# Attention over 50 key tiles: every half of a V product one score slot later, the accumulator's copy one key tile later

### What is the reference?

```python
q = (xn @ q_w + q_b).reshape(B, T, H, dh)        # T = 1024, H = 16, dh = 8
k = (xfn @ k_w + k_b).reshape(B, N, H, dh)       # N = 6404
v = (xfn @ v_w + v_b).reshape(B, N, H, dh)
att = jnp.einsum('bthd,bnhd->btnh', q, k) / np.float32(np.sqrt(dh))
w = jax.nn.softmax(att, axis=2)
y = jnp.einsum('btnh,bnhd->bthd', w, v).reshape(B, T, D)
...
x = x + xattn(layernorm(x), ctx)
x = x + ffn(layernorm(x))
```

### What does the change do?

In the head loop of TensorE a half of a V product is issued one score slot later than before. Before, the two parts of pair m were issued in slots 2m+2 and 2m+3, now in slots 2m+3 and 2m+4. In both versions the first pair of a head has both its parts in one slot, before in slot 3, now in slot 4; the parts that are left from the head before take slots 0 and 1 before, and slots 0, 1 and 2 now. At the end of the last head three parts are left behind the last scores, before it was two. On ScalarE the copy of the accumulator stands ahead of key tile 3 of the next head, before it was tile 2.

```diff
             def head(h, par, next_max, carried=True):
                 for j in range(NT):
-                    if carried and j == 2:
+                    if carried and j == 3:
                         take_sums(h - 1, 1 - par)
...
-                def before(k, part):
-                    if k >= 1:
-                        v_products(par, h, k - 1, part)
-                    elif carried:
-                        v_products(1 - par, h - 1, PAIRS - 1, part)
-
-                for k in range(PAIRS):
-                    scores(par, h, 2 * k)
-                    some(2 * k)
-                    if k != 1:
-                        before(k, 0)
-                    scores(par, h, 2 * k + 1)
-                    some(2 * k + 1)
-                    if k == 1:
-                        before(k, 0)
-                    before(k, 1)
+                def behind(slot):
+
+                    if slot < 3:
+                        if carried:
+                            v_products(1 - par, h - 1, PAIRS - 1 - (slot == 0), (slot + 1) % 2)
+                    elif slot == 4:
+                        for part in range(2):
+                            v_products(par, h, 0, part)
+                    elif slot > 4:
+                        v_products(par, h, (slot - 3) // 2, (slot - 3) % 2)
+
+                for slot in range(2 * PAIRS):
+                    scores(par, h, slot)
+                    some(slot)
+                    behind(slot)
                 if not next_max:
-                    for part in range(2):
-                        v_products(par, h, PAIRS - 1, part)
+                    for slot in range(2 * PAIRS, 2 * PAIRS + 3):
+                        behind(slot)
```

### Where does the old version spend its time?

How to read it: one execution, slowest core, us unless ns; L and a number is a source line. 1 busy time by engine, 2 the same in 40 slices (tenths; PEclk the granted TensorE clock), 3 DMA queues, 4 the chain that set the end, 5 groups by cost and what they waited for, 6 DMA issues and landing times.

```text
span 1155.5 us, 25261 instructions
## 1 busy us (share of the span) xinstructions
PE 1076.4 (93%) x10328; PEld 375.2 (32%) x10328; DVE 1003.6 (87%) x1096; ACT 949.8 (82%) x1750; POOL 100.5 (9%) x175
## 2 busy tenths in 40 slices
PE   3876899999999999999999999999999999998997
PEld 1432232323232323232323232323232322245455
DVE  6889999999999999999999999999999997004453
ACT  3441699999999999999999999999999999975510
POOL 4681000000000000000000000000000000000131
PEclk8897799999999999999999999999999999997999
DMA  6233005010101010101010101010101010100000
GB/s 186 90 104 91 17 17 100 25 46 17 46 18 46 17 46 18 46 18 46 17 46 18 45 18 46 18 47 17 46 18 46 19 33 2 42 1 1 1 1 19
DMA packets 42707, 43.19 MB, mean 37 GB/s; under 512 B 23051, under 2 KB 35077, under 8 KB 42463
## 3 DMA queue, kind: packets, MB, share of 16 engines
q1 hardware_dynamic: 41287, 41.10, 13.7%
q10 hardware_dynamic: 1304, 0.48, 0.3%
HBM read 32.70 MB, written 8.45 MB: 36 GB/s over the span
## 4 chain that ended last, share of the span: by engine, by line
DVE 70%; PE 19%; issue 3%; ACT 3%; POOL 3%; ACTq 1%; SPq 0%; DMA 0%; POOLq 0%; DVEq 0%
DVE space L860 67%; PE AC L1190 5%; PE PS L1177 3%; ACT probs L674 2%; PE PS L1354 2%; PE PS L1112 2%; PE PS L1310 1%; POOL space L485 1%; PE PS L1366 1%; PE PS L1376 1%; POOL space L494 1%; DVE space L793 1%; DVE bn L799 0%; POOL space L499 0%; ACTq L573 0%
## 5 line engine op out<-in xcount | busy, mean ns | idle before, releaser
L860 DVE TENSOR_REDUCE space<-PS 128x2 f32<-128x984 f32 (+1 forms) x832 | 914.1, 1179 | 13.2 <-PE PS L1112 13.1
L674 ACT ACTIVATE probs<-PS 128x512 f32<-128x512 f32 x1600 | 865.2, 597 | 51.3 <-PE PS L1177 39.3
L1190 PE MATMUL AC<-probs,v_head 128*32 128x256 f32 x6400 | 508.5, 391 | 2.1 <-ACT probs L674 0.6
L1112 PE MATMUL PS<-k_op,q_max 64*128 64x492 bf16 (+1 forms) x1664 | 320.1, 378 | 31.7 <-DVE space L860 25.8
L1177 PE MATMUL PS<-q_exp,k_op 64*128 64x512 bf16 x1600 | 323.0, 388 | 9.9 <-ACT probs L674 9.8
L1190 PEld LDWEIGHTS AC<-probs,v_head 128*32 128x32 f32 x6400 | 127.8, 108 | 253.6 <-issue 138.0
L1177 PEld LDWEIGHTS PS<-q_exp,k_op 64*128 64x128 bf16 x1600 | 80.4, 93 | 341.8 <-ACT probs L674 321.8
L1112 PEld LDWEIGHTS PS<-k_op,q_max 64*128 64x128 bf16 x1664 | 95.5, 109 | 91.4 <-DVE space L860 55.0
L516 POOL TENSOR_TENSOR mparts_all<-negmax,zero 128x8 bf16<-128x8 f32 x16 | 3.2, 200 | 652.0 <-DVE negmax L869 652.0
L928 DVE RECIPROCAL rden<-PS 128x48 f32<-128x48 f32 (+1 forms) x3 | 1.2, 413 | 49.0 <-PE PS L1229 49.0
L738 ACT ACTIVATE k_op<-k_op 128x512 f32<-128x512 f32 x16 | 10.1, 629 | 41.0 <-DVE k_op L1013 41.0
(11 more groups left out here) (177 smaller groups left out, 390.7 us busy)
## 6 DMA issues: line engine op xcount, KB each, us to landing
k_op<-k_parts SPq DMA_DIRECT2D x30, 312.0 KB
k_op<-k_parts SPq DMA_DIRECT2D x30, 192.0 KB
k_parts<-space SPq DMA_DIRECT2D x12, 384.0 KB, 2.9
k_op<-k_parts SPq DMA_DIRECT2D x30, 96.0 KB
q_parts<-space SPq DMA_DIRECT2D x7, 256.0 KB, 3.1
q_max<-q_parts SPq DMA_DIRECT2D x32, 56.0 KB
q_exp<-q_parts SPq DMA_DIRECT2D x32, 56.0 KB
space<-in_ctx SPq DMA_DIRECT2D x1, 1632.0 KB, 10.6
```

The source lines that it names most:

```text
L674: s.activation(probs[:, j % PR, hf * HALF:(hf + 1) * HALF], ST[:, st_bank(h, j, hf), :], ACT.Exp).then_inc(exp_done, 1)
L860: v.tensor_reduce(blockmax_v[par][:, c, kb, :], MU[:, u % 2 * 2:u % 2 * 2 + 2, 0:w], axis=AX.X, op=ALU.max).then_inc(mx_done, 1)
L1112: ins = p.matmul(MU[:, u % 2 * 2 + g, 0:w], q_max[par][rows, :].rearrange("r (p c) -> r c p", c=TA // 2)[:, c, :], k_op[par][rows, n0:n0 + ...
L1190: ins = p.matmul(AC[32 * q:32 * q + VW, c0:c1], v_head[par][:, j, :], probs[:, j % PR, hf * HALF + c0:hf * HALF + c1], start=(k == 0 and p ...
```

### What were the times without the change?

| | before |
|---|---|
| median of 3 runs | 1157.91 us (1156.27 to 1159.2) |
| the profiled execution: its time / its span | 1157.22 us / 1155.5 us |
| mean granted TensorE clock of that execution | 0.971 |
| PE (TensorE matmul) busy | 1076.4 us, 93% |
| DVE (VectorE) busy | 1003.6 us, 87% |
| ACT (ScalarE) busy | 949.8 us, 82% |
| chain that ended last, by engine | DVE 70%, PE 19%, issue 3%, ACT 3%, POOL 3% |

### Faster or slower?

Change in run time: -0.21%.

The changed kernel takes 1154.65 us (median of 15 runs, 1151.97 to 1157.67), against 1157.11 us (1154.56 to 1159.38, 15 runs) for the kernel before beside it: 0.9979 of the time, 95% interval 0.9971 to 0.9988. By that ratio it is 2.4 us less: the interval leaves out 1, though the gain is under 0.3%. A second comparison on another occasion gave 0.9974 (0.9964 to 0.9985).

What follows compares the result with a forecast made beforehand. VectorE's max units were taken to bound nearly all the attention, ScalarE the stretch after the last maxima. From 1157.9 us, less at most 3.1, plus at most 0.6, the forecast was likeliest about 1157.7 us, range 1155 to 1160.5.

Steps and rivals of the forecast that it cites:

- the 0.3% that was thought likeliest: Whole kernel: a time within 0.3% of the kernel before, chance 0.84; faster by more 0.09, slower by more 0.07.
- The step that failed: After the last maxima: ScalarE sets the pace, 20 exponentials in 10.60 us, 0.53 us each, not shortened by later V parts.
- The 98.4 us that V's weight loads were said to wait for ScalarE: 160 to 970 us: 297 TensorE waits for exponentials, 98.4 us, which the change removes, but off the path.
- VectorE sets the pace as long as there are row maxima to take: Nearly all the attention: VectorE's max units bound it; from 160 to 970 us the change can take at most 3.1 us.
- The head boundary's wait: Between heads: same shape one slot later, VectorE's wait expected to stay at 0.2 us a head.
- the third V part left over: End of the last head: runs mostly while TensorE would wait for the last exponentials, adding between nothing and 0.55 us.
- The rival for slower: Head boundaries: ScalarE held longer, VectorE dry 0.5 us instead of 0.2 in 15 heads, about 1162.5 us; slower by over 0.3%: 0.07.

### Why was the prediction wrong?

The prediction was 1157.7 us, no change, with a range of 1155 to 1160.5 us. Measured were 1154.65 us, and a ratio of 0.9979 (0.9971 to 0.9988), 2.4 us less. The change stayed within the 0.3% that was thought likeliest, but it was a gain, and the forecast had no term for it.

**The step that failed.** The prediction held that, once the last row maxima are taken, ScalarE sets the pace, since its timeline showed 20 exponentials in an unbroken row, 0.53 us each, and that V parts issued later don't shorten this. So this stretch stood at nothing in the sum. But 0.53 us was not ScalarE's limit. It was a mean: of four exponentials, those of one pair of key tiles, three started 0.48 to 0.49 us behind the one before and one 0.68 us, and the records of 0.60 us, each overlapping the next, hid the late one. That one was waiting for its scores. Every second V part waited for the exponential just made, and the scores behind it in TensorE's queue came that much late. A pair of key tiles took 2.13 us; with the V parts one slot later it takes 1.96 us, and the starts lie 0.49 us apart. Over three rows of 52, 18 and 20 exponentials in the last two heads the times went from 28.11, 9.42 and 10.60 us to 27.04, 8.95 and 9.92 us, 2.22 us together.

**The main cause.** From the last maxima to the last copy of the accumulator the kernel takes 75.05 us before and 72.76 us after, 2.29 us less, nearly all of the 2.4 us measured. With V parts later in this stretch alone (the end of head 14, and head 15) it took 72.75 us and the kernel had 0.9962 of its time (0.9950 to 0.9974). With V parts later everywhere else the stretch took 75.34 us and the kernel had 0.9994 (0.9985 to 1.0004).

**Two readings beside it.** The 98.4 us that V's weight loads were said to wait for ScalarE, 297 times between 160 and 970 us, were taken for what the change removes. It did not remove them: they are 100.7 us after, 312 times. The wait that the change did remove lay outside that stretch, in the last two heads: from 972 to 984 us the profile puts such a wait down to ScalarE 5 times before, and not once after. And ScalarE did not set the pace all the way from the last maxima to the end either: in the middle of the last head, from 1013 to 1035 us before the change, it sat idle for 0.47 to 0.62 us ahead of every two to six exponentials, waiting for scores, and the idle times in the kernel after are the same within 0.01 us.

**What held.** VectorE sets the pace as long as there are row maxima to take, and the change moves nothing there: its waits between 160 and 970 us are 3.1 us before and 3.2 us after, 14 times 0.2 us in both. The head boundary's wait stayed as it was. At the very end the third V part left over was expected to add up to 0.55 us; it added nothing, the last exponential, sixteen matmuls (1.11 us) and the copy being as before. The rival for slower, VectorE dry for 0.5 us at each boundary, did not come about.

**What was not seen.** At the start of head 0 VectorE waited 1.33 us in the profiled execution before and not at all after. TensorE's granted clock is 0.50 ahead of it, its lower level, 1.2 GHz, and in the six traces without added matmuls it rises between 127 and 131 us. The first sixteen V matmuls, issued in one slot, take 1.93 us at the lower level and 1.07 us at the higher. The sixteen matmuls and VectorE's wait behind them go together in all seven traces:

| V parts of head 0 | sixteen matmuls, us | VectorE's wait, us |
|---|---|---|
| old order (the kernel before, and twice the one changed in the last two heads alone) | 1.93, 1.88, 1.53 | 1.33, 0.86, 0.52 |
| one slot later (the whole change twice, and the one changed everywhere but there) | 1.64, 1.39, 1.07 | 0.62, 0.37, 0.00 |
| old order, TensorE kept at work ahead | 1.07 | 0.00 |

That the clock makes this wait is shown by the last line: with matmuls that nothing reads put ahead of the head, the clock was at 1.00 from 120 us on, and the wait went with the order of the V parts unchanged. That kernel as a whole was not faster: 0.9995 of the time (0.9981 to 1.0010). Whether V parts issued one slot later meet the higher clock more often is not shown: the means of three traces each are 0.90 and 0.33 us, 0.57 us apart, too few to be called settled, and its part in the measured time was not resolved.

**Open.** By their ratios V parts later in the late heads alone gained 4.4 us in one comparison and 3.8 us in another, the whole change 2.4 and 3.0 us, while the traces show the same 2.3 us in the late heads for both. Side by side their medians were 0.7 us apart, with overlapping intervals, and V parts later everywhere else cost 0.5 us at most by the interval. The rest may be the stages behind the attention, which took between 106.6 and 108.5 us in seven traces without a change in their code, and the clock at the start of head 0; no run told these apart. What holds a pair of key tiles at 1.96 us now is open too: TensorE waits 0.09 us in a slot for a score bank that ScalarE frees, while ScalarE starts its exponentials 0.49 us apart; no run changed either.

### What carries over to other kernels?

An unbroken row of instructions on an engine's timeline doesn't show that the engine is at its limit: take the distance of the starts, (length - one record) / (count - 1), and compare it with what the same instruction reaches elsewhere in the trace; here 0.53 against 0.49 us, both in the kernel before, and the difference was a wait hidden by overlapping records. When one stage runs under another limit than the rest, cost the change in each stage: this one is worth nothing that could be measured in the 14 heads under VectorE, and 2.3 us in the last two. And a consumer that waits in an in-order queue for the newest result delays the producer's next input behind it; one slot of lag took that wait out of the loop here, with five buffers for the exponentials.

### What did the runs show of the hardware?

In the 10 us from 112 us on, ahead of head 0, TensorE was at work for 5.42 us and its granted clock stayed at 0.50 in the kernel after; in the kernel before it was 5.61 us, at 0.50 too. After:

```profile
112.00:122.00 10.00, 5.42 (x18) 1.05 (x18) 10.00 (x11) 0.00 (x0) 0.54 (x3) 0.50 0.03 1
```

The clock rose behind a stretch in which TensorE was at work without a break, at a moment that differs from one execution to the next: the sixteen matmuls of one and the same order took 1.93, 1.88 and 1.53 us. Of "TensorE: Matmul & The Clock Gate", section "What's actually happening", the Trainium skill's statement that the number of matmuls run at the low clock differs from run to run of the same kernel agrees with this. The stretch from 1050 to 1070 us, just behind the attention, had mean granted clocks from 0.62 to 0.83 over the seven traces, and the kernel's end, from the last copy on, took between 106.6 and 108.5 us. The two longest ends, 108.48 us in the first traces of the kernels before and after, had the two lowest of these clocks, 0.62 and 0.67. That spread of 1.9 us is most of what the change is worth.
